# First routing: one of the four base rows of each round on GpSimd

### What is the reference?

```python
x = x + 0.5 * _L0_ffn_ref(_layernorm(x), w_router, w_gate, w_up, w_down)
x = x + _L0_attn_ref(_layernorm(x), Wq, bq, Wk, bk, Wv, bv, Wo, bo)
x = x + 0.5 * _L0_ffn_ref(_layernorm(x), w_router, w_gate, w_up, w_down)
# in _L0_ffn_ref, for each of T = 8192 tokens and E = 32 experts:
logits = xt @ w_router
probs = softmax(logits); top1 = argmax(probs); gate = probs[top1]
pos = cumsum(onehot(top1)) - 1
accepted = pos < C
slot = where(accepted, top1 * C + pos, E * C)
...
return xt + out_tok          # xt: the normalised token
```

### What was edited?

In the first routing, row 3 of each round's base is computed by GpSimd with one `tensor_scalar` (multiply by a per-partition number, add another), and ScalarE computes rows 0 to 2. GpSimd does the even round's row before it waits for the pair's slots, and the odd round's row after four of the eight scatters. It counts its rows on a semaphore of its own, `s_side`; who waited for four rows of ScalarE now waits for three and for that one.

```diff
+    OURS = TJ if attn else TJ - 1
...
+        s_side = sem("s_side")
...
             def load(r):
                 sp.wait_ge(s_tp, past((TJ + 1) * (r - NX + 1) - 1))
-                sp.wait_ge(s_base, past(TJ * (r - NX + 1)))
+                sp.wait_ge(s_base, past(OURS * (r - NX + 1)))
+                if not attn:
+                    sp.wait_ge(s_side, past(r - NX + 1))
...
             def store_base(r):
-                sp.wait_ge(s_base, TJ * (r + 1))
+                sp.wait_ge(s_base, OURS * (r + 1))
+                if not attn:
+                    sp.wait_ge(s_side, r + 1)
...
+            def last_base(r):
+                j = TJ - 1
+                pool.wait_ge(s_lin, 2 * (r + 1))
+                pool.wait_ge(s_base_stored[r % 2], 16 * (r // 2))
+                nc.gpsimd.tensor_scalar(base[r % 2][:, j, :], x[r % NX][:, j, :], grow[r % 2][:, j:j + 1],
+                                        shift[r % 2][:, j:j + 1], ALU.mult, ALU.add).then_inc(s_side, 1)
+
+            if not attn:
+                last_base(0)
+                last_base(1)
             for w in range(NR):
                 par = w % 2
+                if not attn and w + 1 < NR:
+                    last_base(2 * w + 2)
                 pool.wait_ge(s_slots, w + 1)
                 for j in range(TR):
+                    if not attn and w + 1 < NR and j == TR // 2:
+                        last_base(2 * w + 3)
                     nc.gpsimd.indirect_dma_start(
...
-                bases(0, range(TJ))
+                bases(0, range(OURS))
...                                   # and so for the other three calls of bases in the first routing
-                dve.wait_ge(s_base, past(TJ * (r - 1)))
+                dve.wait_ge(s_base, past(OURS * (r - 1)))
+                if not attn:
+                    dve.wait_ge(s_side, past(r - 1))
```

More of the change, by code:

```diff
@@ L425, in _ @@
                 copy_turned(0)
-                bases(0, range(TJ))
+                bases(0, range(OURS))
                 copies(1, range(TJ))
                 copy_turned(1)
-                bases(1, range(TJ))
+                bases(1, range(OURS))
                 for w in range(NR):
@@ L437, in _ @@
                         norm(r + 1)
-                        bases(r, range(TJ))
+                        bases(r, range(OURS))
                         copies(r + 1, range(TJ))
@@ L443, in _ @@
                     if r < NG:
-                        bases(r + 1, range(TJ))
+                        bases(r + 1, range(OURS))
         @block.vector
```

### What does the profiler show before the change?

How to read it: one execution, slowest core, us unless ns; L and a number is a source line. 1 busy time by engine, 2 the same in 40 slices (tenths; PEclk the granted TensorE clock), 3 DMA queues, 4 the chain that set the end, 5 groups by cost and what they waited for, 6 DMA issues and landing times. The chain is left out here.

```text
span 4270.2 us, 68887 instructions
## 1 busy us (share of the span) xinstructions
PE 4013.6 (94%) x24768; PEld 2619.5 (61%) x24768; DVE 2955.1 (69%) x3985; ACT 2105.1 (49%) x3591; POOL 2434.5 (57%) x1500
## 2 busy tenths in 40 slices
PE   5499999979999959999999999999996969999999
PEld 4398998968888833333333333333335758998998
DVE  6677777756666657777777777777744867777776
ACT  6533333322222226777777777777772443333332
POOL 2443443316555537888888888888881333343342
PEclk7799999989999969999999999999998989999999
DMA  7455555535555554566555565556636845555553
GB/s 247 167 192 175 190 191 173 187 137 171 178 175 180 165 136 111 136 139 140 137 130 135 139 141 138 130 133 139 140 83 226 287 172 201 188 196 172 183 196 103
DMA packets 493061, 700.29 MB, mean 164 GB/s; under 512 B 217684, under 2 KB 220008, under 8 KB 492752
## 3 DMA queue, kind: packets, MB, share of 16 engines
q1 hardware_dynamic: 459824, 628.83, 51.8%
q0 software_dynamic: 30720, 66.62, 4.1%
q10 hardware_dynamic: 2208, 0.79, 0.1%
HBM read 518.55 MB, written 194.54 MB: 167 GB/s over the span
## 5 line engine op out<-in xcount | busy, mean ns | idle before, releaser
L1726 DVE TENSOR_REDUCE att_big<-att_mx 128x2 f32<-128x2048 f32 x508 | 1164.9, 2293 | 460.4 <-PE att_mx L1767 460.3
L1665 ACT ACTIVATE att_p<-att_st 128x512 f32<-128x512 f32 x2048 | 1086.8, 602 | 434.1 <-PE att_st L1786 370.9
L1625 POOL TENSOR_TENSOR att_pairsum<-att_p,att_p 128x1024 f32<-128x1024 f32 x512 | 1207.7, 2384 | 132.8 <-ACT att_p L1665 114.9
L1786 PE MATMUL att_st<-att_q,att_k 128*128 128x512 f32 x2048 | 695.9, 441 | 0.5 <-ACT att_p L1665 0.5
L1786 PEld LDWEIGHTS att_st<-att_q,att_k 128*128 128x128 f32 x2048 | 332.4, 189 | 500.4 <-ACT att_p L1665 332.9
L1796 PE MATMUL att_st<-att_p,att_v 128*32 128x512 f32 x4096 | 535.7, 607 | 0.0
L920 ACT ACTIVATE e_sg<-e_gp 128x320 f32<-128x320 f32 x256 | 112.2, 438 | 731.9 <-PE e_up L184 731.9
L901 DVE TENSOR_TENSOR e_w<-e_raw,e_w 128x2048 fp32r<-128x2048 f32 x192 | 439.0, 2286 | 41.7 <-ACT e_w L896 41.7
L896 ACT ACTIVATE e_w<-e_raw 128x2048 fp32r<-128x2048 f32 x192 | 367.0, 1912 | 54.3 <-DMA e_raw<-in_w_gate 48.8
L870 POOL DMA_INDIRECT x<-e_xg,e_meta x64 | 102.3, 1599 | 409.7 <-DVE e_xg L963 387.7
L870 POOL DMA_INDIRECT out<-e_xg,e_meta x64 | 102.3, 1599 | 408.3 <-DVE e_xg L963 386.3
(11 more groups left out here) (162 smaller groups left out, 7630.9 us busy)
## 6 DMA issues: line engine op xcount, KB each, us to landing
e_raw<-in_w_gate SPq DMA_DIRECT2D x64, 1024.0 KB, 8.6
e_raw<-in_w_up SPq DMA_DIRECT2D x64, 1024.0 KB, 11.1
e_raw<-in_w_down SPq DMA_DIRECT2D x64, 1024.0 KB, 5.5
att_q<-q SPq DMA_DIRECT2D x192, 256.0 KB, 5.3
att_k<-k SPq DMA_DIRECT2D x192, 256.0 KB, 7.4
att_mq<-q SPq DMA_DIRECT2D x128, 256.0 KB, 3.8
r_ao<-ao SPq DMA_DIRECT2D x32, 1024.0 KB, 10.0
r_x<-in_x SPq DMA_DIRECT2D x16, 1024.0 KB, 8.3
```

The source lines that it names most:

```text
L1625: nc.gpsimd.tensor_tensor(out=pairsum[h][g][:, :], in0=pr[h][2 * g][:, :], in1=pr[h][2 * g + 1][:, :], op=ALU.add).then_inc(s_add, 1)
L1665: nc.scalar.activation(pr[h][kt][:, half(c)], st[u % NB], ACT.Exp, scale=SCALE).then_inc(s_exp, 1)
L1726: nc.vector.tensor_reduce(out=big[p % 2][:, :, qt], in_=src[:, :, :, :].rearrange("p h c k -> p h (c k)"), axis=AX.X, op=ALU.max).then_inc ...
L1786: nc.tensor.matmul(st[u % NB], kst[b][:, h, kt * P:(kt + 1) * P], qst[b][:, h, half(c)], start=True, stop=True).then_inc(s_st, 1)
```

### How fast was the old version?

| what | value |
|---|---|
| time, median of 3 runs | 4313.95 us (4313.47 to 4316.73) |
| the profiled execution: its own time, its span | 4272.0 us, 4270.2 us |
| first routing: last scatter on GpSimd ends at | 171.8 us |
| picking of a pair begins (first MAX8): first pair, two in the middle, last | 30.02, 119.45, 136.67, 152.93 us |
| 118.6 to 135.8 us: busy PE, DVE, ACT, POOL | 9.56, 14.14, 13.71, 8.05 us |
| the same stretch: granted TensorE clock, DMA share | 0.77, 0.35 |
| 67.0 to 84.2 us: granted TensorE clock, DMA share | 0.62, 0.76 |

### What happened to the run time?

About level: a run takes 0.40% less time than it did.

The time after is 4297.5 us (4294.3 to 4300.83, 6 runs) against 4313.85 us before (4311.0 to 4316.73, 6 runs). The ratio is 0.9960, 95% interval 0.9950 to 0.9971: 16.35 us faster.

The account below looks back on a forecast made before the run. A chain between ScalarE, TensorE and VectorE was taken to bound the first routing. Saving 0.73 to 1.09 us in seven pairs (5.1 to 7.6), plus about 1 us in first and last rounds, gave 6 to 8.7 us: 4307 us, range 4302 to 4313.

Parts of the forecast that it names:

- The length of a pair, 17.2 us, read from one trace: First routing, about 171 us of the profiled 4270: pairs of rounds were said to repeat every 17.2 us, no engine full.
- One base row is 0.73 us of ScalarE: ScalarE in the first routing: four base rows take 2.92 us, so one row less saves 0.73 us, twice a pair.
- Of the odd round's row 0.36 us or nothing counts, the even round's counts in full: Odd row: products behind VectorE's one-hot leave about 0.36 us, nothing at TensorE's half clock; even row: no slack, 0.73 us counts.
- GpSimd has the room; its rows cost nothing but a later store: GpSimd idles 6.94 us a pair before its scatters; two rows take 2.7 us; buffers should cover the odd row's later store.
- The strongest way to slower, a GpSimd row of 4 us,: GpSimd's two-operand row costs 4 us, not 1.34; pairs lengthen about 1.5 us, time about 4325 us; slower by over 0.2%: 0.07.
- the 6.94 us of room: GpSimd's idle time in each pair of the first routing before its scatters, where the moved rows were to fit.

### Why the prediction missed

The forecast was 4307 us, 4302 to 4313, most likely within 0.2%; the time is 4297.5 us, a ratio of 0.9960.

**The main cause.** In the timed executions, signals between the engines arrive late while GpSimd issues its eight scatters of a pair one behind the other: engines start up to 3.7 us after what they wait for has ended. With one scatter instead of eight the pairs of the first routing took 17.7 us, with eight 23.5 us, the loads and stores being the same. (Part of that difference may go with TensorE's granted clock, 0.77 against 0.58; of pairs at 0.63 one took 19.46 us with one scatter and one 22.53 us with eight.) The change shortens what the lateness costs in two ways. Its row for the odd round stands between the fourth and the fifth scatter and breaks the train just where VectorE's pick and ScalarE's copies pass: a mere fill of an unread tile at that place, with all base rows left on ScalarE, gave 14.5 us (ratio 0.9964), and the row computed on GpSimd in addition gave 11.0 us with its break (0.9972) and nothing with the eight scatters unbroken (0.9998). And ScalarE has one row less to do: with that row left out of the kernel, and no break, 13.5 us (0.9968). Either alone gives most of the 16.35 us of the change, each against the kernel before as timed beside it. They do not add up, and either alone takes most of the same waits away: from 45 to 150 us the copies waited 18.0 us for late signals before, 1.9 us with the row left out, 2.5 us with the fill, and not at all with the change itself.

**Step by step.**

- *The length of a pair, 17.2 us, read from one trace.* True of that execution and not of the kernel as it is timed. It took 4272.0 us, the timed ones 4311 to 4317 us; in a second trace of the kernel before, of an ordinary execution (4310.73 us), the pairs behind the first take 23.5 us. The 42 us stood in the table of the times, and were not asked about. This is the step that failed first: waits for late signals, which the change takes away, are not in the trace that the sum was made from.
- *One base row is 0.73 us of ScalarE.* Right: three rows take 2.21 us, four 2.92 us.
- *Of the odd round's row 0.36 us or nothing counts, the even round's counts in full; 0.73 to 1.09 us a pair, 6 to 8.7 us in all.* Too small. With the row left out, the first pair, in which nothing is scattered until its last 2 us, fell from 17.49 to 15.40 us. Of these 2.09 us the two rows are 1.27 us by the start of the second round's copies (0.56 and 0.71 us, against 0.36 and 0.73 us at most in the sum). The other 0.82 us is TensorE: the eight transposes that follow ran at a granted clock of 0.50 (the lower level, 1.2 GHz) and took 1.94 us, after 4.28 us of idle; with three rows on ScalarE they came after 3.58 us of idle, ran at 1.00 (2.4 GHz) and took 1.11 us. The six pairs behind fell by 1.8 us each (23.51 to 21.72). Where signals are late, a shorter chain also gets ahead of the lateness: the third copy of the even round starts 2.97 us after the pick instead of 7.31 (medians of six pairs). The turned copy then gives most of it back, 10.71 instead of 11.45 us.
- *GpSimd has the room; its rows cost nothing but a later store.* The cost was right: 0.85 us for a row, against 1.34 us that was assumed, and the stores that wait for it (up to 10.9 us) show up in no wait of another engine. What was missed is that the place of the row is itself worth a gain, 14.5 us for a fill in its place. The sum had no term for it.
- *The strongest way to slower, a GpSimd row of 4 us,* did not come about. Its own sum was loose: two such rows exceed the 6.94 us of room by 1.06 us, not 1.5, which makes about 4321 us rather than 4325.

**Shared ports and recorded ends.** The Trainium skill, page "SBUF — State Buffer", section "Terms", says that VectorE and GpSimd arbitrate for a shared pair of ports and that the loser blocks, while TensorE and ScalarE have their own. In the second trace of before it is ScalarE's copies that wait most for late signals (18.0 us of 105), and they wait for TensorE, so the trace does not agree with that as the cause here. The Trainium skill, page "Perfetto Trace Analysis", section "DMA Instruction — SWDGE (GPSIMD)", says that the recorded end of such an instruction is that of its last descriptor and not of the data moved. That fits the trace as far as it goes: a scatter is recorded with 0.97 us, and landed 3.2 us after its issue (median of the first trace).

**What stays open.** Why eight scatters in a row make signals late, and one does not, no run here shows; nor whether the fill helps because something empties in the meantime or because it moves the later scatters out of the way. Why the execution of 4272.0 us had no late signals with the same eight scatters stays open as well; none of the 47 timed executions of that kernel came below 4304.9 us. So the scatters are needed for the lateness, but are not shown to be enough for it. Whether the change is faster than either of its halves alone is not resolved: the ratios, 0.9950 to 0.9971 for the change, 0.9950 to 0.9978 for the fill and 0.9957 to 0.9980 for the row left out, overlap.

### What carries over to other kernels?

Hold the profiled execution's own time against the timed runs before reading a length out of it; here the first profiled execution was 38.7 us shorter than the second, 35.3 us of it in the very stage that was changed. Where an engine waits for signals whose producers have long ended, and one group of GpSimd's scatters runs through all those waits, look at how the scatters are spaced before counting the work of the waiting engine. And test a move of work by its halves, the work taken away and the work put in: here the row taken from ScalarE alone gave 13.5 us, and the row put on GpSimd alone 11.0 us, where both together gave 16.35.

### What did the runs show of the hardware?

- While eight indirect scatters followed one another every 1.28 us, VectorE and ScalarE started up to 2.55 and 3.7 us after what they waited for had ended, and the semaphore updates stood late in the trace, an engine's own among them (VectorE's, 2.47 us). With one scatter a pair no copy of a transpose waited over 0.8 us, and VectorE's step took 0.09 us. So it was in one execution with eight scatters (4272.0 us), too.
- With one fill of 0.98 us between the fourth and fifth scatter each pair took 2.2 us less (23.51 to 21.27 us).
- GpSimd's multiply-and-add of 128x512 float32 with two per-partition operands took 0.85 us on average, shorter than its two-tensor operation of that size (1.34 us).
- From 45 to 150 us the granted TensorE clock was 0.74 of full speed in the first trace of before, 0.58 in the second and 0.58 after; TensorE worked 63.75, 59.79 and 65.30 us of the 105. There the gain is not one of the clock: pairs at 0.63 and 0.62 took 22.53 us before and 21.07 us after. In the first pair 0.82 us of it is: eight transposes took 1.94 us at a granted 0.50, and 1.11 us at about full clock, where less idle time had gone before them (3.58 us instead of 4.28).
